# Attention and mixture of experts: split weights of all experts resident over dead attention buffers, experts chunk by chunk

### What is the reference?

```python
# x (4, 256, 128), context (4, 256, 256), 16 heads of 64, 8 experts of width 512, top 2; all float32
x = x + layernorm(cross_attention(layernorm(x), context))     # softmax over 256 keys and one null key
flat = layernorm(x).reshape(1024, 128)                        # the experts' input, called xn2 in the kernel
logits = flat @ router_w.T + router_b
topk_vals, topk_idx = top_k(logits, 2)
topk_w = softmax(topk_vals)
out = 0
for e in range(8):                                            # every expert on every token
    cw = sum(where(topk_idx == e, topk_w, 0), -1)
    y = gelu(flat @ w1[e].T + b1[e])                          # (1024, 512)
    out = out + (y @ w2[e].T + b2[e]) * cw[:, None]
x = x + layernorm(out + flat) * ln_w + ln_b
```

### Which lines change?

All split buffers of the attention (`wk_s`, `wq_s`, `xnT`, `ctxT`, `wv_s`) become views of one buffer `big`, and the split weights of all eight experts are laid over it (`Ws`). There are three raw buffers. In the last batch ScalarE makes the high halves 0 to 11 (two for each expert) and GpSimd the low ones; halves 12 to 15 follow among the first experts, high on ScalarE, low on VectorE. The units go chunk 0 with all experts, then chunk 1, without loops. All four high halves of a hidden block are made by ScalarE. The norms of the second half of the tokens are put between the units; the sums and the result of chunk 0 come in units 9 and 10.

```diff
+        big = sb("big", [P, E * 4 * FF], F32R)
+        wk_s = big[:, 0:4096].rearrange("p (r k n) -> p r k n", r=2, k=CK)
+        wq_s = big[:, 4096:6144].rearrange("p (r n) -> p r n", r=2)
+        xnT = big[:, 6144:8192].rearrange("p (r n) -> p r n", r=2)
+        ctxT = big[:, 8192:12288].rearrange("p (r k n) -> p r k n", r=2, k=CK)
+        wv_s = big[:, 12288:16384].rearrange("p (r k n) -> p r k n", r=2, k=CK)
+        Ws = big[:, :].rearrange("p (e w r n) -> p e w r n", e=E, w=2, r=2)
...
+        ON_POOL = 12
+        def place(u):
+            return u % E, u // E
...
+            def load_expert(e):
+                if e >= RAW:
+                    wait_lo(sp, 2 * (e - RAW) + 2)
...
# GpSimd
+            def split_lo(*halves):
+                for h in halves:
+                    pool.wait_ge(w_hi, h + 1)
+                    for c in range(0, FF, M):
+                        last = pool.tensor_tensor(part(h, 1)[:, c:c + M], raw(h)[:, c:c + M],
+                                                  part(h, 0)[:, c:c + M].bitcast(F32), ALU.subtract)
+                    last.then_inc(w_lo_pool, 1)
...
-                        split(p // 6, p // 6, {1: (0,), 2: (1,), 6: (0, 1)}[p])
+                    if last:
+                        split_lo(*{1: (0,), 2: (1, 2), 3: (3,), 4: (4, 5), 5: (6,), 6: (7, 8, 9), 7: (10, 11)}[p])
...
# ScalarE
+                    act.activation(part(h, 0), raw(h), ACT.Copy).then_inc(w_hi, 1)
...
+                    if last:
+                        split_hi(*{1: (0, 1), 2: (2, 3), 3: (4,), 4: (5, 6), 5: (7, 8), 6: (9, 10), 7: (11,)}[p])
...
+            for u in range(UNITS_E):
+                gelus(u)
+                if u == 1:
+                    split_hi(12, 13)
+                elif u == 2:
+                    split_hi(14, 15)
+                elif u == 5:
+                    input_transposed(1, Rb)
...
# TensorE
+            logits(0)
+            pe.wait_ge(pnT_sb, 3)
+            up(0)
+            gates_transposed(0)
+            for u in range(UNITS_E - 1):
+                up(u + 1)
+                if u == 1:
+                    outputs(2)
+                elif u == 4:
+                    input_transposed(1, Rb)
+                elif u == 5:
+                    pe.wait_ge(cwT_ok, 1)
+                    logits(1)
+                elif u == 7:
+                    gates_transposed(1)
+                elif u == 9:
+                    pe.wait_ge(cwT_ok, 2)
+                    sums_transposed(0)
+                down(u)
             last_down(0)
-            sums_transposed(0)
             last_down(1)
...
# VectorE
-                        if not peeled(k):
-                            dve.wait_ge(gelu_done, 16 * k + 4 * i + FC)
-                            dve.tensor_copy(Hs[:, 0, slot, :], Hf[:, f, :]).then_inc(h_hi3, 1)
...
+            null_transposed(2, S[:, 0, 0, :])
+            largest(0)
+            output_statistics(1)
+            hidden(0)
+            gates(0)
+            gates_transposed(0)
+            attended(1)
+            for u in range(UNITS_E - 1):
+                hidden(u + 1)
+                gated(u)
+                if u == 0:
+                    input_statistics(1)
+                elif u == 1:
+                    output_statistics(2)
+                    experts_input(1)
+                elif u == 2:
+                    attended(2)
+                    split_lo(12)
+                    input_statistics(2)
+                elif u == 3:
+                    split_lo(13)
+                    experts_input(2)
+                elif u == 4:
+                    input_transposed(1, Rb)
+                    split_lo(14)
+                elif u == 5:
+                    largest(1)
+                    split_lo(15)
+                elif u == 6:
+                    gates(1)
+                elif u == 7:
+                    gates_transposed(1)
+                elif u == 9:
+                    sum_statistics(0)
+                elif u == 10:
+                    scaled_sums(0)
+                    result(0)
```

More of the change, by code:

```diff
@@ L45 @@
 CT = CH // P
+RAW = 3
+UNITS_E = CHUNKS * E
 VP = 4
@@ L69, in build @@
         x1 = xn
[L70 to L73, removed]
+        big = sb("big", [P, E * 4 * FF], F32R)
[5 more added lines that the diff above has]
+        Ws = big[:, :].rearrange("p (e w r n) -> p e w r n", e=E, w=2, r=2)
         wout_s = sb("wout_s", [P, 2, PAIRS, DIM], F32R)
-        ctxT = sb("ctxT", [P, 2, CK, TOK], F32R)
         ctxV = sb("ctxV", [P, 2, CK, M], F32R)
@@ L91, in build @@
         xn2T = sb("xn2T", [P, 2, TOK], F32R)
-        Wraw = sb("Wraw", [P, 2, 2, FF])
-        wv_raw = Wraw[:, :, :, :].rearrange("p s w n -> p (s w n)").rearrange("p (k n) -> p k n", k=CK)
-        Ws = wk_s
+        Wraw = sb("Wraw", [P, RAW, 2, FF])
+        wv_raw = Wraw[:, 0:2, :, :].rearrange("p s w n -> p (s w n)").rearrange("p (k n) -> p k n", k=CK)
         acc = sb("acc", [P, TOK])
@@ L154, in build @@
         GROUPS = [range(0, CT), range(CT, CT + QT), range(CT + QT, TILES)]
+        NTH = [(1, 2), (3, 4), (5, 6)]
         ENDS = [(range(0, CT), Ob), (range(CT, CT + 2), Rb), (range(CT + 2, TILES), S[:, 0, 0, :])]
@@ L180, in build @@
         cw_st, cwB_ok = sem("cw_st"), [sem("cwB_ok0"), sem("cwB_ok1")]
-        wraw_ok, wsplit = [sem("wraw_ok0"), sem("wraw_ok1")], sem("wsplit")
+        wraw_ok = [sem(f"wraw_ok{i}") for i in range(RAW)]
+        w_hi, w_lo_pool, w_lo_dve = sem("w_hi"), sem("w_lo_pool"), sem("w_lo_dve")
         w1_done, gelu_done, h_hi, h_lo, w2_done, y_part, y_done = (
@@ L185, in build, with wait_lo, raw, part @@
         pool_past, act_past = sem("pool_past"), sem("act_past")
[L187 to L197, removed]
+        ON_POOL = 12
+        def place(u):
+            return u % E, u // E
+        def wait_lo(eng, halves):
+            if halves > ON_POOL:
+                eng.wait_ge(w_lo_dve, halves - ON_POOL)
+            else:
+                eng.wait_ge(w_lo_pool, halves)
+        def raw(h):
+            return Wraw[:, h // 2 % RAW, h % 2, :]
+        def part(h, r):
+            return Ws[:, h // 2, h % 2, r, :]
         block = stack.enter_context(nc.Block())
@@ L217, in _ @@
             sp.dma_start(wout_raw, wout).then_inc(ld_wout, 16)
[L219 to L225, removed]
+            def load_expert(e):
+                if e >= RAW:
+                    wait_lo(sp, 2 * (e - RAW) + 2)
+                for w, source in enumerate((w1_t, w2_t)):
+                    sp.dma_start(Wraw[:, e % RAW, w, :], source[e, :, :]).then_inc(wraw_ok[e % RAW], 16)
             sp.wait_ge(wv_hi, 2)
             sp.wait_ge(wv_lo, 2)
-            load_expert(0, 0)
-            load_expert(1, 1)
+            for e in range(RAW):
+                load_expert(e)
             def store_gates(c):
@@ L235, in store_gates, with gates @@
                 sp.wait_ge(cw_st, 16 * (c + 1))
[L237 to L260, removed]
+            def gates(u):
+                e, c = place(u)
+                if u >= 2:
+                    sp.wait_ge(y_part, u - 1)
+                sp.dma_start(cwB[:, u % 2, :], cw_dram[e:e + 1, c * CH:(c + 1) * CH].to_broadcast([P, CH])).then_inc(cwB_ok[u % 2], 16)
+            for e in range(RAW, E):
+                load_expert(e)
+            for c in range(CHUNKS):
+                store_gates(c)
+                for e in range(E):
+                    gates(c * E + e)
             for n, (ts, _) in enumerate(ENDS):
@@ L362, in tail_power @@
             def tail_power(g, n):
-                power(GROUPS[g], NORMS + 2 * g + n + 1)
+                power(GROUPS[g], NORMS + NTH[g][n])
             def gap(c):
@@ L398, in _ @@
             body(B - 1, True)
-            tail_power(1, 0)
-            tail_power(1, 1)
             gap(0)
[L403 to L409, removed]
+            for g in (1, 2):
+                for n in range(2):
+                    tail_power(g, n)
             pool.wait_ge(x1_ok, len(GROUPS))
             pool.wait_ge(xn2_ok, len(GROUPS))
[L413 to L419, removed]
+            for t in range(0, TILES, 2):
+                last = pool.tensor_tensor(x_sb[:, t:t + 2, :], x1[:, t:t + 2, :], l2b[:, None, :].to_broadcast([P, 2, DIM]), ALU.add)
+            last.then_inc(xb_ok, 1)
+            gap(1)
             for n, (ts, _) in enumerate(ENDS):
@@ L530, in input_transposed, with split_hi @@
                 act.activation(acc[:, c * CH:(c + 1) * CH], bank[:, :], ACT.Copy).then_inc(acc_ok, 1)
+            def split_hi(*halves):
+                for h in halves:
+                    if h == 0:
+                        act.wait_ge(qk_mm, UNITS * B)
+                    elif h == ON_POOL:
+                        act.wait_ge(v_mm, VP * B)
+                    if h % 2 == 0:
+                        act.wait_ge(wraw_ok[h // 2 % RAW], 32 * (h // 2 // RAW + 1))
+                    act.activation(part(h, 0), raw(h), ACT.Copy).then_inc(w_hi, 1)
             def body(b, last):
```

(169 more changed lines are left out.)

### Where does the old version spend its time?

How to read it: one execution, slowest core, us unless ns; L and a number is a source line. 1 busy time by engine, 2 the same in 40 slices (tenths; PEclk the granted TensorE clock), 3 DMA queues, 4 the chain that set the end, 5 groups by cost and what they waited for, 6 DMA issues and landing times.

```text
span 311.0 us, 6199 instructions
## 1 busy us (share of the span) xinstructions
PE 284.1 (91%) x1940; PEld 227.4 (73%) x1940; DVE 239.8 (77%) x585; ACT 210.7 (68%) x549; POOL 135.0 (43%) x220
## 2 busy tenths in 40 slices
PE   6697999999999999999999978899899989999970
PEld 6686877778777878778786745768677768888850
DVE  3898697858468774777675398687969999999986
ACT  3756677867568874777765495469498768788920
POOL 2796395443244342254242667230248335326011
PEclk9979999999999999999999999999999999999996
DMA  6910400000000000000000010202041412311201
GB/s 215 394 43 0 135 4 2 0 2 0 2 0 0 0 0 0 0 0 0 0 0 2 6 63 0 70 1 70 0 140 34 133 49 91 135 34 50 62 26 67
DMA packets 7763, 14.22 MB, mean 46 GB/s; under 512 B 944, under 2 KB 1968, under 8 KB 7744
## 3 DMA queue, kind: packets, MB, share of 16 engines
q1 hardware_dynamic: 7456, 13.67, 13.0%
q10 hardware_dynamic: 288, 0.32, 0.3%
HBM read 13.43 MB, written 0.56 MB: 45 GB/s over the span
## 4 chain that ended last, share of the span: by engine, by line
PE 52%; DVE 25%; issue 10%; ACT 8%; POOL 2%; DMA 1%; DVEq 1%; SPq 0%; ACTq 0%; POOLq 0%
PE Rb L613 21%; PE Ob L666 9%; PE Tb L653 9%; DVE QK L952 8%; PE S L641 7%; ACT V L583 4%; DVE tmp L1244 3%; DVE QK L1234 2%; DMA V<-in_wq 1%; PE S L613 1%; DVE st L957 1%; POOL Pr L315 1%; ACT Pr L469 1%; DVE acc L1250 1%; DVE xn L974 1%
## 5 line engine op out<-in xcount | busy, mean ns | idle before, releaser
L315 POOL TENSOR_SCALAR Pr<-Pr,rden 128x256 f32<-128x256 f32 x128 | 59.0, 482 | 90.4 <-DVE rden L1051 90.4
L469 ACT ACTIVATE Pr<-S,nm 128x256 f32<-128x256 f32 x128 | 58.8, 479 | 0.0
L583 ACT ACTIVATE V<-S,cols_sb 128x512 f32<-128x512 f32 x64 | 43.2, 676 | 17.6 <-DVE QK L952 9.2
L952 DVE TENSOR_TENSOR QK<-V,QK 128x512 fp32r<-128x512 f32 x64 | 49.0, 798 | 6.8 <-ACT QK L589 6.5
L613 PE MATMUL S<-xn2T,wk_s 128*128 128x512 f32 x192 | 47.2, 394 | 0.3 <-ACT V L583 0.3
L879 PE MATMUL Tb<-QK,wk_s 128*128 128x512 f32 x180 | 44.6, 394 | 3.0 <-DVE QK L952 3.0
L879 PEld LDWEIGHTS Tb<-QK,wk_s 128*128 128x128 f32 x180 | 33.2, 188 | 12.0 <-DVE QK L952 3.2
L613 PEld LDWEIGHTS S<-xn2T,wk_s 128*128 128x128 f32 x192 | 35.5, 188 | 8.8 <-ACT V L583 1.4
L1039 DVE TENSOR_REDUCE mx<-S 128x4 f32<-128x1024 f32 x32 | 39.1, 1222 | 2.2 <-PE S L641 0.8
L589 ACT ACTIVATE QK<-V 128x512 fp32r<-128x512 f32 x56 | 35.4, 632 | 2.8
L653 PE MATMUL Tb<-ident,Pr 128*128 128x128 f32 x256 | 33.7, 274 | 3.4 <-POOL Pr L315 3.4
(11 more groups left out here) (167 smaller groups left out, 445.9 us busy)
## 6 DMA issues: line engine op xcount, KB each, us to landing
Wraw<-in_w_t SPq DMA_DIRECT2D x16, 256.0 KB, 3.5
Pr<-cw_scratch SPq DMA_DIRECT2D x16, 256.0 KB, 3.3
Wraw<-in_wv SPq DMA_DIRECT2D x2, 512.0 KB, 8.1
PT<-in_wk SPq DMA_DIRECT2D x1, 768.0 KB, 6.5
acc<-in_wout SPq DMA_DIRECT2D x1, 512.0 KB, 9.3
V<-in_wq SPq DMA_DIRECT2D x1, 384.0 KB, 5.1
x_sb<-in_x SPq DMA_DIRECT2D x1, 384.0 KB, 6.8
yT<-in_ctx_t SPq DMA_DIRECT2D x1, 384.0 KB, 7.8
```

The source lines that it names most:

```text
L315: last = pool.tensor_scalar(Pr[:, p % 2, h, q, :], Pr[:, p % 2, h, q, :], rden[:, p % 4, h * QT + q:h * QT + q + 1], 1.0, ALU.mult, ALU.mult)
L469: last = act.activation(Pr[:, p % 2, h, q, :], S[:, p % 2, h, q * M:(q + 1) * M], ACT.Exp, bias=nm[:, p % 4, i:i + 1], scale=SCALE, accum_ ...
L583: act.activation(Hf[:, f, :], Hb[f], ACT.Gelu, bias=b1_sb[:, bass.ds(2 * FC * k + place(k, i)[0] * FC + f, 1)]).then_inc(gelu_done, 1)
L952: return dve.tensor_tensor(dst, full, hi.bitcast(F32), ALU.subtract)
```

### How fast was the old version?

| | us |
|---|---|
| median of 3 runs | 314.6 (314.53 to 317.62) |
| the profiled execution, its time | 313.25 |
| its span | 311.0 |
| PE busy | 284.1 (91%) |
| DVE busy | 239.8 (77%) |
| ACT busy | 210.7 (68%) |
| POOL busy | 135.0 (43%) |

### Faster or slower?

New time over old: 1.1445, so slower.

The kernel after takes 359.75 us (median of 4, 359.14 to 360.66), the one before 314.56 us: a ratio of 1.1445, interval 1.1408 to 1.1482. It is slower by 14%, where 307.5 us (range 301 to 312.5), 2% faster, was forecast.

A forecast was written before the change was run, and what follows sets the result against it. TensorE was taken to bound the expert stage, nearly at its limit. The terms -5 - 1.5 - 3 + 3.5 = -6, rounded to -7, took 314.6 to 307.5 us, range 301 to 312.5.

The forecast's parts named there:

- ScalarE then makes all four copies: Expert stage: ScalarE, with about 0.56 us more than its 0.68 us beat, needs some 5.05 us per unit, under TensorE's 5.2.
- the gain of 5 us in the stage: Expert stage: resident weights, no VectorE cast and idle GpSimd remove stalls; after new idling and VectorE work, 5 us gained.
- The rival that was named: Last batch's halves wholly on the path, 7 us ScalarE, 5 GpSimd, and ScalarE pacing experts: 318 us; slower by over 1% 0.12.
- 217 ns a matmul: Expert stage: TensorE's time per matmul, from 46 in 10 us; sixteen units of 24 matmuls then need 83.5 us.
- stalls to win: Expert stage, 99 us from first product to last result: about 12 us are stalls, most in stretches with 38 to 41 matmuls.
- TensorE idles some 4.5 us before up(1): Start of the experts: gates_transposed(0) waits behind hidden(0), whose last copy ends near 208.8 us, so TensorE idles some 4.5 us.
- The last batch of the attention, 3.5 us: Last batch: five high halves on ScalarE delay the chain, two low halves on GpSimd delay experts' input some 2 us; 3.5 charged.
- -6 was taken as -7: Total of the terms: -5 - 1.5 - 3 + 3.5 = -6, rounded to -7 for stalls that may shrink further.
- The earlier start of the experts: Before the expert stage: starting up(0) ahead of outputs(2) gives 1.5 us.
- The shorter tail: End of the kernel: chunk 0's sums, norm and result leave the tail, 2.5 to 3 us gained.

### Why was the prediction wrong?

The main cause of the loss is one wait. Before it makes the first high copy of a unit, ScalarE waited for the down product of the unit two back (a unit is one expert on 512 tokens: up product, Gelu, high and low halves, down product); in the changed kernel it waits for the one just before. The changed kernel took 359.75 us; with this wait alone set back by one it took 320.4 us (ratio to before 1.018, interval 1.0142 to 1.0218, instead of 1.1445). The other way round, the kernel before with nothing but this wait made stricter took 345.81 us against 315.05. Late in the stage a unit takes 7.5 us in both slow kernels and 5.4 in both others.

- **"ScalarE then makes all four copies, 5.05 us per unit, just under TensorE's 5.2", and the gain of 5 us in the stage built on it: this step failed.** It compared the busy time of two engines and took for granted that they overlap. The wait forbids it: 7.5 us a unit were measured. The diff shows both halves of the fault: the line that gives `w2_done`, the count of finished down products, a start of 1 is removed from TensorE's program, VectorE's waits on the same count are lowered by one to match (4k + i + 2 becomes u + 1), and ScalarE's is not (4k + i, the same number, becomes u). I read the new wait and never asked which unit it names. The expert stage, from its first up product to the last transpose of the sums, grew from 100.0 to 145.9 us; with the wait set back it took 105.7. Busy shares do not show such a thing: ScalarE's fell from 68 to 62%.
- **The rival that was named (318 us: the halves of the last batch wholly on the path, and ScalarE the pace of the experts) was the wrong one.** The last batch cost 4.1 us and not the 12 it named. That ScalarE is the pace was tested as well: with the wait set back it still makes every copy, and a unit takes TensorE's 5.4 us; with the strict wait kept and the last of the four copies back on VectorE the kernel took 358.33 us (356.12 and 360.54), which cannot be told from the 359.14 to 360.66 of the changed kernel.
- **217 ns a matmul was too small.** It came from dividing a window by its count, 46 in 10 us, and the count takes in matmuls that lie across its edges. By start times twelve of them take 2.72 us, 227 ns each, and a unit 5.44 us, in the kernel before too, over five units:

```profile
255.60 2.88 PE L879 MATMUL Tb<-QK,wk_s 128*128 128x512 f32 x12
...
282.80 2.88 PE L879 MATMUL Tb<-QK,wk_s 128*128 128x512 f32 x12
```

  So 16 units need 87 us and not 83.5, and of the 99 us only 8 were stalls to win, not 12. The 5 us of gain in the stage was too much even without the wait: with it set back and the gates worked out earlier the stage took 99.3 us, 0.7 less than before.
- **"TensorE idles some 4.5 us before up(1)", as the gates of chunk 0 come behind the low halves of the first unit: right in mechanism and size, 4.88 us, with a price left out.** The mean granted clock is 0.66 from 212 to 216 us, around the end of that gap, and the next twelve matmuls take 4.31 us instead of 2.88. With the wait set back and the gates worked out ahead of the first low halves the kernel took 313.1 us (0.9944, interval 0.9904 to 0.9983) instead of 320.4. The expert stage became 6.4 us shorter by it (105.7 to 99.3). So the stall, with the lower clock behind it, cost about 6 us and not 4.5, and it, too, was not the price of the idea but of an order.
- **The last batch of the attention, 3.5 us for the weight halves made in it: the size came out, 4.1 us measured, in part by luck.** From its first null transpose to the output projection it took 31.7 us instead of 27.6. The charge rested mostly on five high halves of 0.6 us on ScalarE. With eight of the twelve high halves left out the stretch took 31.5 us, against 31.2 and 31.7 with all of them: no effect shows. With eight of the twelve low halves left out of GpSimd it took 30.0, so they are 1.2 to 1.7 us of it. The granted clock was 0.55 from 190 to 197 us in the changed kernel and 1.00 before, which the charge did not have; how the rest divides stays open.
- **The sum: -6 was taken as -7 "for stalls that may shrink further", with nothing behind it.** The terms themselves give 308.6 us.
- **The earlier start of the experts, with the first up product ahead of the last output products, 1.5 us: right, 1.6 us. The shorter tail, with chunk 0's sums and result done in the stage, 2.5 to 3 us: nearly, 2.2 us.**

The Trainium skill, in Perfetto Trace Analysis, section Optimization Strategy, says to look for the gaps of the engine that matters and for the semaphore that ends each. The waits of this trace agree: ScalarE waited 53.3 us in 14 times for the down products. For a forecast the same question has to be put to the waits of a diff.

### What carries over to other kernels?

When a change touches the start value of a counter that engines wait on, recount every wait on it, on each engine, and write down for each which earlier unit must be done; a wait that is one too strict shows in no busy share, and here cost 39 us. A pipeline's beat is the longest cycle through its waits, so draw that cycle (copy, Gelus, up, down, copy: 7.5 us) before comparing engine loads (about 5.1 us of ScalarE, 5.4 of TensorE). An engine in program order should not meet a product that waits for a long chain, such as the gates, right where its pipeline is filling.

### What did the runs show of the hardware?

- A stall costs more than its length. In the changed kernel the granted clock of TensorE fell after gaps of several microseconds and stayed low while it worked again:

```profile
213.26 1.00 PE L782 MATMUL Ob<-ident,cw 128*8 128x128 f32 x4 [4.88 <-DVE cw L1153]
...
213.92 4.31 PE L601 MATMUL S<-xn2T,big 128*128 128x512 f32 x12
...
218.06 2.89 PE L868 MATMUL Tb<-QK,big 128*128 128x512 f32 x12
```

  The mean clock was 0.951 in it, 0.987 before. The two levels are 1.2 and 2.4 GHz; with a mean of 0.66 from 212 to 216 us the 4.31 us are a mix of both. The Trainium skill, in TensorE: Matmul & The Clock Gate, section What's actually happening, has the engine at 1.2 GHz once it has been idle; this trace agrees for the pause of 4.88 us. Three pauses of 2.5 to 2.9 us further on were each followed by a clock of 0.66 to 0.67 over 5 us. Gaps of 0.3 to 0.6 us in every unit, from 300 to 340 us, left the clock at 1.00. A pause is not needed for it to fall: with the wait set back and the gates worked out earlier it was 0.57 from 178 to 182 us, although TensorE was busy throughout the 6 us ahead; in the kernels before and after it was 1.00 there. No run isolates why.
- VectorE's four normalizations into the experts' input take 2.81 us while GpSimd subtracts low halves (in the kernel after and with the wait set back, first row), and 1.12 us in the kernel in which eight of those halves were left out (second row):

```profile
197.08 2.81 DVE L945 TENSOR_SCALAR xn<-xn,mv,rstd 128x128 f32<-128x128 f32 x4 [0.34 <-POOL rstd L359]
```

```profile
194.09 1.12 DVE L945 TENSOR_SCALAR xn<-xn,mv,rstd 128x128 f32<-128x128 f32 x4 [0.57 <-POOL rstd L359]
```

  The kernel before already paid most of this, 2.70 us, as its own halves of the second expert fell in the same place. In the expert stage the addition to `acc` went from 1010 to 692 ns on average. In the kernel before ten of the fifteen took 0.69 to 0.73 us, and the five that took 1.01 to 2.05 us each ran beside an operation of GpSimd; in the kernel after, where GpSimd has little left to do there, all fifteen took 0.69 us. The Trainium skill, in Perfetto Trace Analysis, section Optimizing Scalar/DVE Operations, says that GpSimd and VectorE share a read port of SBUF; both sets of figures agree with it.
